# A cross-attention and mixture-of-experts layer: the routed stage with a tile's second product ahead of a later tile's first product, a second PSUM set, and three reorderings in the attention stage

## The chip, the cores and the metric

The kernel is one program on one core of a Trainium2 chip. The metric is device time in microseconds (us). A profiled execution gives a span, from the first to the last instruction, and a trace. TensorE does the matrix products and writes PSUM; VectorE and ScalarE read PSUM; GpSimd (POOL) and SyncE (SP) mainly issue transfers here; POOL also does some copies and small arithmetic. Every engine runs its own list of instructions, and the lists meet at semaphores.

## The reference

Four sequences of 1024 tokens with 1024 features (4096 tokens in all) pass through two residual layers; eight experts of 704 hidden columns, two of them for each token:

```python
# _layernorm: no weights
def xattn(logits, feats, Wq, bq, Wk, bk):
    query = einsum('bnc,dc->bnd', feats, Wq) + bq
    key   = einsum('bnc,dc->bnd', feats, Wk) + bk
    attention = softmax(einsum('bnd,bmd->bnm', query, key), axis=-1)
    return einsum('bln,bmn->blm', logits, attention)

def ffn(x):
    scores = sigmoid(xt @ gate_w.T)
    sel = top_k(scores + expert_bias, 2)
    # rows sorted by expert, each times its score, in bfloat16
    h = silu(ragged_dot(rows, w1)) * ragged_dot(rows, w3)
    routed = ragged_dot(h, w2)
    shared = silu(xt @ sw1.T) * (xt @ sw3.T) @ sw2.T
    return shared.at[tok_idx].add(routed)

x = x + xattn(_layernorm(x), ctx, Wq, bq, Wk, bk)
x = x + ffn(_layernorm(x))
```

## The kernel before, in words

The tokens are 32 tiles of 128 rows (`NT`). The program runs in stages: queries and keys; attention; the shared expert's hidden layer with the routing; the routed stage; the shared expert's second product, where the routed rows are added. Products outside the routed stage are made of float32 values split into a high and a low part, each product being three matmuls.

**Attention stage.** In iteration t, TensorE forms `sums(t)` (line 1562: 48 matmuls, tile t's rows times the attention matrix) and the `energy` of tile t + 10 (6 matmuls). `AHEAD` is 8: tile u = t + 8 is the tile whose attention rows are transposed in iteration t. From tile 9 on that goes by DMA: ScalarE splits the row in two planes (`att_parts`, line 845), SP issues the transposing transfer (`turn_att`, line 493), POOL joins the planes (`join_att`, line 705), ScalarE rounds (`att_high`), and VectorE takes the rest (`att_low`, line 1117). For `sums(t)` VectorE also makes the low part of the input (`x_low`, line 1124); after it VectorE adds (`add_sums`), takes statistics (`sum_stats`), POOL makes the reciprocal deviation (`rstd_sums`, lines 694 to 698) and VectorE normalises (`normal`, line 1158). SP's list in iteration t is `load_xt`, `turn_att`, the stores of the results, and at its end `load_x(t + 2)`, which waits for `normal(t - 1)` and for the store of x1. From t = 24 on the same lists also hold early pieces of the next stage (`load_early`, `early_high`, `early_low`), three per iteration.

**Routed stage.** The planner in the kernel cuts the sorted rows into `ET` = 71 tiles of 128 rows. For tile t, TensorE forms the first product (`routed_up`, line 1694: 8 chunks of three matmuls, into `pc`, both banks, and one bank of `pa`). ScalarE takes silu of the gate columns in two pieces, 192 and 512 columns wide (`routed_silu`, line 1039). VectorE multiplies by the up columns (`routed_product`, line 1442) into `rh`; SP turns `rh` by a transposing transfer into `ht` (`turn_h`, line 607). TensorE forms the second product from `ht` (`routed_down`, line 1706: 12 matmuls into `pb`, both banks). ScalarE copies its left half out (`y_left`, line 1047) and stores it, VectorE copies its right half (`y_right`, line 1450).

Waits: `routed_up(t)` waits for the products of tile t - 1 (`v_rh`), because all tiles use one PSUM set. `routed_down(t)` waits for the turned tile (`d_ht`) and for both copies of tile t - 1's result (`a_y`, `v_y`), because `pb` is there once. All eight PSUM banks are `pa`, `pb`, `pc`, `pd` with two banks each; `pd` and a bank of `pa` are not used in this stage. TensorE's list is up(t), down(t - 2), and so on (lines 1721 to 1728). The lists of the two reading engines are:

```python
            for t in range(ET):            # ScalarE, line 1073
                routed_silu(t)
                if t >= 2:
                    y_left(t - 2)
                    store_y(t - 2)

            for t in range(ET):            # VectorE, line 1475
                routed_product(t)
                if t >= 2:
                    y_right(t - 2)
```

Row tiles are loaded four ahead by SP (`load_g`), expert weights by POOL into three buffers.

Of the kernel before, what the change touches and what calls it, by code (L numbers as in the profile page):

```python
# [20 lines left out]
NT = TOK // P  # L21
# [4 lines left out]
E, HID = 8, 704  # L26
REST = HID - 512
# [22 lines left out]
AHEAD = 8  # L50

BYPE = AHEAD + 1
# [3 lines left out]
def nth(n, ring):  # L56

    return 16 * (n // ring + 1)
# [234 lines left out]
def build(nc, x, xt, ctxt, wqk, bqk, gate_w, ebias, w13, w2, sw13, sw2, out):  # L293
# [10 lines left out]
    with ExitStack() as ctx:  # L304
        s = Sems(ctx, nc)
        m = Mem(nc, ctx)
# [60 lines left out]
        for b in range(NB - 1):  # L367
            for p in range(5 if b == 0 else 3):
                first = len(late)
# [27 lines left out]
        for b in range(NB):  # L397
            for j in range(JT):
                at = (b, j + 2) if b == 0 else (b, j) if b < NB - 1 else (b - 1, ITEMS - 1) if j < 2 else (b, 0)
                dispatched[at] += (JT * b + j,)  # L400

        def last_bank(t):
            return (m.pa, m.pc, m.pb, m.pd)[t % 4]

# [12 lines left out]
        def sync_program(eng):  # L417
# [10 lines left out]
            def load_xt(t):  # L428
                if t >= 2:
                    eng.wait_ge(s.a_xh, t - 1)  # L430
                    eng.wait_ge(s.v_xl, t - 1)
                eng.dma_start(m.xraw[t % 2][:], xt[t]).then_inc(s.d_xt[t % 2], 16)
# [38 lines left out]
            def store_x1(t):  # L471
                eng.wait_ge(s.v_x1, t + 1)
                eng.dma_start(x1_d[t], m.xr[t % 3][:]).then_inc(s.d_x1[t % 3], 16)

            def store_x2p(t):
                eng.wait_ge(s.a_x2p, t + 1)
                eng.dma_start(x2p_d[t], m.x2p[:].rearrange("p h two n -> p h (two n)")).then_inc(s.d_x2p[t % 2], 16)

            def load_early(n):
                if n >= 2:  # L480
                    eng.wait_ge(s.a_s1, n - 1)
                    eng.wait_ge(s.v_s1, n - 1)
                if early[n] == (-1, 0):
                    for t in range(JT):
                        eng.wait_ge(s.d_x2p[t % 2], nth(t, 2))
                if early[n][0] < 0:
                    eng.dma_start(m.pl1[n % 2][:], early_piece(n)[0],
                                  transpose=True).then_inc(s.d_s1[n % 2], 16)
                else:
                    eng.dma_start(m.st1[n % 2][:].rearrange("p (c n) -> p c n", n=P), early_piece(n)[0]).then_inc(  # L490
                        s.d_s1[n % 2], 16)

            def turn_att(u):
                n = u - BYPE
                eng.wait_ge(s.a_atp, n + 1)
                if n >= 1:
                    eng.wait_ge(s.g_attj, n)
                eng.dma_start(m.att_t[:], m.atp[:].rearrange("p two n -> p (two n)"), transpose=True).then_inc(s.d_att, 16)

            for t in range(NT):  # L500
                if t + 2 < NT:
                    load_xt(t + 2)
                if BYPE <= t + AHEAD < NT:
                    turn_att(t + AHEAD)
                if t == 24:
                    eng.wait_ge(s.g_attj, NT - BYPE)
                if t >= 24:
                    load_early(3 * (t - 24))
                if t >= 2:
                    store_x2p(t - 2)  # L510
                if t >= 24:
                    load_early(3 * (t - 24) + 1)
                if t >= 1:
                    store_x1(t - 1)
                if t >= 24:
                    load_early(3 * (t - 24) + 2)
                if 12 <= t + 12 < NT:
                    load_q(t + 12)
                if t % BT == 0 and BT <= t + 2 * BT - 1 and t // BT + 2 < B:
                    load_k(t // BT + 2)  # L520
                if t + 2 < NT:
                    load_x(t + 2)
                if t == 4:
                    eng.wait_ge(s.c_pool, CONSTS)
                    for i in range(IDLE):
                        r = E * REG + i * P
                        eng.dma_start(rows_d[r:r + P, :], m.zeros[:]).then_inc(s.d_idle, 16)
# [139 lines left out]
        def gpsimd_program(eng):  # L667
# [37 lines left out]
            def join_att(u):  # L705
                n = u - BYPE
                eng.wait_ge(s.d_att, 16 * (n + 1))
                if n >= 1:
                    eng.wait_ge(s.v_attl, u)
                eng.tensor_copy(halves(m.att_r), planes(m.att_t)).then_inc(s.g_attj, 1)  # L710

            rstd_rows(0)
            for t in range(NT):
                if t >= 1:
                    rstd_sums(t - 1)
                if BYPE <= t + AHEAD < NT:
                    join_att(t + AHEAD)
                if t + 1 < NT:
                    rstd_rows(t + 1)
            rstd_sums(NT - 1)  # L720
# [91 lines left out]
        def scalar_program(eng):  # L812
# [225 lines left out]

            def routed_silu(t):
                eng.wait_ge(s.p_ru, t + 1)  # L1040
                gates = (m.pc[:, 1, 0:REST], m.pc[:, 0])
                for i, cols in enumerate(PARTS):
                    if t >= 1:
                        eng.wait_ge(s.v_rh, 2 * (t - 1) + i + 1)
                    eng.activation(m.sil[:, cols], gates[i], ACT.Silu).then_inc(s.a_sil, 1)  # L1045
# [45 lines left out]
        def vector_program(eng):  # L1091
# [19 lines left out]
            def inverse(u):  # L1111
                eng.wait_ge(s.a_exp, u + 1)
                if u >= 2:
                    eng.wait_ge(s.a_att, u - 1)
                eng.reciprocal(m.rinv[u % 2][:], m.rsum[u % 2][:]).then_inc(s.v_inv, 1)
# [95 lines left out]
            for t in range(NT):  # L1211
                u = t + AHEAD
                if t >= 1:
                    add_sums(t - 1)
                shift(t)
                if u + 1 < NT:
                    maximum(u + 1)
                if t >= 1:
                    sum_stats(t - 1)
                if u + 1 < NT:  # L1220
                    inverse(u + 1)
                if t >= 24:
                    early_low(3 * (t - 24))
                if t >= 1:
                    normal(t - 1)
                if t >= 24:
                    early_low(3 * (t - 24) + 1)
                if 2 <= t + 1 < NT:
                    x_low(t + 1)
                if u < NT:  # L1230
                    att_low(u)
                if t >= 24:
                    early_low(3 * (t - 24) + 2)
                if t + 1 < NT:
                    row_stats(t + 1)
# [206 lines left out]
            def routed_product(t):  # L1442
                if t >= HR:
                    eng.wait_ge(s.d_ht[t % HR], nth(t - HR, HR))
                ups = (m.pc[:, 1, REST:2 * REST], m.pa[:, 0])
                for i, cols in enumerate(PARTS):
                    eng.wait_ge(s.a_sil, 2 * t + i + 1)
                    eng.tensor_tensor(m.rh[t % HR][:, cols], m.sil[:, cols], ups[i], ALU.mult).then_inc(s.v_rh, 1)  # L1448
# [59 lines left out]
        def tensor_program(eng):  # L1508
# [185 lines left out]
            def routed_up(t, place, up_loaded):  # L1694
                eng.wait_ge(s.g_w, up_loaded)
                eng.wait_ge(s.d_g[t % GR], nth(t, GR))
                if t >= 1:
                    eng.wait_ge(s.v_rh, 2 * t)
                for c in range(DC):
                    for to, first, cols in ((m.pc[:, 0], 0, 512), (m.pc[:, 1, 0:2 * REST], 512, 2 * REST),  # L1700
                                            (m.pa[:, 0], HID + REST, 512)):
                        ins = eng.matmul(to, m.gt[t % GR][:, c, :], m.we[:, bass.ds(place + (c * 2 * HID + first), cols)],  # L1702
                                         start=c == 0, stop=c == DC - 1)
                ins.then_inc(s.p_ru, 1)

            def routed_down(t, place, down_loaded):
                eng.wait_ge(s.g_w, down_loaded)
                eng.wait_ge(s.d_ht[t % HR], nth(t, HR))
                if t >= 1:
                    eng.wait_ge(s.a_y, t)  # L1710
                    eng.wait_ge(s.v_y, t)
                for c in range(HC):
                    for i in (0, 1):
                        ins = eng.matmul(m.pb[:, i], m.ht[t % HR][:, c, :],  # L1714
                                         m.we[:, bass.ds(place + (DC * 2 * HID + c * D + i * 512), 512)], start=c == 0, stop=c == HC - 1)
                ins.then_inc(s.p_dn, 1)
# [3 lines left out]
            before = []  # L1720
            for t in range(ET):
                place, up_loaded, down_loaded = plan_of(t)
                routed_up(t, place, up_loaded)
                if t >= 2:
                    routed_down(t - 2, *before[0])
                before = (before + [(place, down_loaded)])[-2:]
            routed_down(ET - 2, *before[0])
            routed_down(ET - 1, *before[1])
# [75 lines left out]
```

## Time and profile before

| what | us |
|---|---|
| median of 2 runs | 1789.85 (1789.0 to 1790.7) |
| the profiled execution | 1786.88 |
| its span | 1785.3 |
| TensorE busy in the span | 1746.6 (98%) |
| VectorE busy | 790.3 (44%) |
| ScalarE busy | 694.2 (39%) |
| GpSimd busy | 274.2 (15%) |

The granted TensorE clock is given as a share of 2.4 GHz; its mean over the span is 0.994. A busy engine is one that works on an instruction; waiting at a semaphore is idle. The ends of matmuls are modelled in the profile, and neighbouring matmuls overlap in it, so the distance between starts is the better measure of their pace.

### The profile page before, as it was taken

Reading aid. Unit: us, or ns where it says so; the run is one execution under the profiler, and the core shown is the slowest. Engines: PE = TensorE matmul, PEld = TensorE weight load, DVE = VectorE, ACT = ScalarE, POOL = GpSimd, SP = SyncE. Lnnn points to the kernel's source line nnn. Section 1 sums busy time; section 2 is a strip of 40 time slices with the busy share of each in tenths; the row PEclk is TensorE's granted clock in tenths of the full one; section 3 lists DMA queues with packets and bytes.
Section 4 is the critical chain, followed back from the end, with each engine's and each line's share of the span. In section 5 each row is a group of like instructions: output and inputs, shape, how many; then the busy total and the mean of one; then the engine's idle time right before and its main releaser. Section 6 shows DMA issues by size and latency. Waiting matters only on the chain.

```text
span 1785.3 us, 24436 instructions
## 1 busy us (share of the span) xinstructions
PE 1746.6 (98%) x7957; PEld 1243.1 (70%) x7957; DVE 790.3 (44%) x1290; ACT 694.2 (39%) x884; POOL 274.2 (15%) x366
## 2 busy tenths in 40 slices
PE   8889999999999999999999999999999999999998
PEld 6678788877778778778778644444444444688887
DVE  5667788886733223222224122222322232465655
ACT  5666777767465355455352011112211122111010
POOL 0022333331101111111012000000000000222221
PEclk9989999999999999999999999999999999999999
DMA  6459888788655345335335899994799996687775
GB/s 242 158 149 265 237 224 221 214 236 230 214 147 165 100 137 136 106 118 141 107 118 179 174 181 190 202 179 101 149 193 175 183 186 119 214 269 245 258 249 185
DMA packets 337556, 325.78 MB, mean 182 GB/s; under 512 B 257824, under 2 KB 267168, under 8 KB 336544
## 3 DMA queue, kind: packets, MB, share of 16 engines
q1 hardware_dynamic: 307472, 231.14, 50.6%
q0 software_dynamic: 19744, 74.46, 18.6%
q10 hardware_dynamic: 10224, 18.62, 3.1%
q8 instruction: 75, 1.23, 0.3%
q14 instruction: 41, 0.34, 0.1%
HBM read 190.91 MB, written 107.48 MB: 167 GB/s over the span
## 4 chain that ended last, share of the span: by engine, by line
PE 77%; DVE 7%; ACT 5%; issue 5%; DMA 3%; POOL 1%; SPq 0%; ACTq 0%; DVEq 0%; POOLq 0%
PE ps_a L1631 15%; PE ps_b L1631 12%; PE ps_c L1702 12%; PE ps_b L1714 10%; PE ps_a L1702 7%; PE ps_a L1745 3%; PE ps_d L1745 3%; PE ps_b L1745 3%; PE ps_c L1745 3%; DMA att_t<-atp 2%; PE ps_a L1569 2%; DVE keep_nmax L1108 2%; PE ps_b L1569 2%; DVE keep_bs L1134 1%; ACT att L867 1%
## 5 line engine op out<-in xcount | busy, mean ns | idle before, releaser
L1702 PE MATMUL ps_c<-we,rt_gt 128*128 x1136 | 307.8, 353 | 3.9 <-DVE rt_rh L1448 3.9
L1631 PE MATMUL ps_a<-xt,wu 128*128 128x512 f32 x1152 | 266.1, 390 | 0.0
L1631 PEld LDWEIGHTS ps_a<-xt,wu 128*128 128x128 f32 x1152 | 215.6, 188 | 44.7
L1631 PE MATMUL ps_b<-xt,wu 128*128 128x512 f32 x960 | 222.4, 390 | 0.0
L1702 PE MATMUL ps_a<-we,rt_gt 128*128 x568 | 215.3, 379 | 0.0
L1631 PEld LDWEIGHTS ps_b<-xt,wu 128*128 128x128 f32 x960 | 179.6, 188 | 37.7
L1714 PE MATMUL ps_b<-we,rt_ht 128*128 x852 | 195.5, 379 | 2.0 <-DVE rl_y L1454 2.0
L1702 PEld LDWEIGHTS ps_c<-we,rt_gt 128*128 128x128 bf16 x1136 | 111.1, 98 | 111.9 <-issue 5.0
L1045 ACT ACTIVATE rl_sil<-ps_c 128x192 f32<-128x192 f32 (+1 forms) x142 | 58.1, 461 | 285.8 <-PE ps_a L1702 285.8
L1448 DVE TENSOR_TENSOR rt_rh<-rl_sil,ps_c 128x192 bf16<-128x192 f32 x71 | 25.2, 354 | 292.1 <-ACT rl_sil L1045 292.1
L1569 PE MATMUL ps_a<-att,rows_xh 128*128 128x512 f32 x512 | 142.1, 398 | 11.1 <-DVE rows_xl L1126 5.9
L1714 PEld LDWEIGHTS ps_b<-we,rt_ht 128*128 128x128 bf16 x852 | 83.3, 98 | 99.2 <-issue 2.9
L1569 PE MATMUL ps_b<-att,rows_xh 128*128 128x512 f32 x512 | 138.6, 390 | 0.8 <-DVE rows_xl L1126 0.7
L1569 PEld LDWEIGHTS ps_a<-att,rows_xh 128*128 128x128 f32 x512 | 98.1, 193 | 34.0 <-DVE rows_xl L1126 7.0
L1569 PEld LDWEIGHTS ps_b<-att,rows_xh 128*128 128x128 f32 x512 | 95.8, 188 | 21.7 <-DVE rows_xl L1126 2.0
L1702 PEld LDWEIGHTS ps_a<-we,rt_gt 128*128 128x128 bf16 x568 | 55.6, 98 | 66.8
L1071 ACT CAST hsplit_hh<-blocks_hb 128x768 fp32r<-128x768 f32 x28 | 23.4, 834 | 192.4 <-PE ps_a L1745 48.1
L807 POOL DMA_INDIRECT late_yd<-y_d,keep_slot_all x64 | 62.5, 977 | 210.3 <-DVE late_xd L1493 137.7
L1051 ACT CAST rl_y<-ps_b 128x512 bf16<-128x512 f32 x71 | 41.6, 586 | 128.5 <-PE ps_b L1714 128.5
L1244 DVE TENSOR_TENSOR xt<-raw,xt 128x512 fp32r<-128x512 f32 x56 | 38.7, 692 | 102.9 <-ACT xt L988 102.9
L1454 DVE CAST rl_y<-ps_b 128x512 bf16<-128x512 f32 x71 | 49.1, 692 | 78.5 <-PE ps_b L1714 78.5
L1493 DVE TENSOR_TENSOR late_xd<-late_xd,late_yd 128x1024 f32<-128x1024 f32 x64 | 78.1, 1220 | 12.7 <-DMA late_yd<-y_d,keep_slot_all 11.6
(228 smaller groups left out, 2540.4 us busy)
## 6 DMA issues: line engine op xcount, KB each, us to landing
we<-in_w POOLq DMA_DIRECT2D x32, 704.0 KB, 7.5
y_d<-rl_y ACTq DMA_DIRECT2D x71, 256.0 KB, 4.1
rows_xraw<-in_xt SPq DMA_DIRECT2D x32, 512.0 KB, 5.2
rows_xr<-in_x SPq DMA_DIRECT2D x32, 512.0 KB, 3.5
x_d<-rows_xr SPq DMA_DIRECT2D x32, 512.0 KB, 4.1
x2p_d<-rows_x2p SPq DMA_DIRECT2D x32, 512.0 KB, 3.3
hid_xo<-x_d SPq DMA_DIRECT2D x32, 512.0 KB, 3.8
late_xd<-x_d SPq DMA_DIRECT2D x32, 512.0 KB, 4.8
```

The lines of the kernel that those rows point to most:

```text
L807: eng.indirect_dma_start(m.yd[t % 3][:, k], None, y_d, bass.IndirectOffsetOnAxis(ap=m.slot_all[:, k, t:t + 1], axis=0)).then_inc(s.d_yd[t ...
L1045: eng.activation(m.sil[:, cols], gates[i], ACT.Silu).then_inc(s.a_sil, 1)
L1051: eng.copy(m.y[t % 2][:, 0:512], m.pb[:, 0]).then_inc(s.a_y, 1)
L1108: eng.tensor_reduce(m.nmax[u % 2][:], energies(u)[:].rearrange("p h n -> p (h n)"), AX, ALU.max, negate=True).then_inc(s.v_max, 1)
L1244: eng.tensor_tensor(low, late_raw(n), high.bitcast(F32), ALU.subtract).then_inc(s.v_s2, 1)
L1454: eng.tensor_copy(m.y[t % 2][:, 512:], m.pb[:, 1]).then_inc(s.v_y, 1)
L1493: eng.tensor_tensor(m.xd[t % 4][:], m.xd[t % 4][:], m.yd[t % 3][:, k], ALU.add).then_inc(s.v_s, 1)
L1569: ins = eng.matmul(o[:, h], x[t % 2][:, c, :], m.att[b % 2][:, hl, c, h * 512:(h + 1) * 512], start=first and c == 0, stop=last and c == D ...
L1631: ins = eng.matmul(bank[:, i], m.wu[k][:, hw, c, :], xb[:, hx, c, :], start=first and c == 0, stop=last and c == DC - 1)
L1702: ins = eng.matmul(to, m.gt[t % GR][:, c, :], m.we[:, bass.ds(place + (c * 2 * HID + first), cols)], start=c == 0, stop=c == DC - 1)
L1714: ins = eng.matmul(m.pb[:, i], m.ht[t % HR][:, c, :], m.we[:, bass.ds(place + (DC * 2 * HID + c * D + i * 512), 512)], start=c == 0, stop= ...
L1745: ins = eng.matmul(to[:, i], h[:, c, :], w[:, c, i * 512:(i + 1) * 512], start=n == 0, stop=n == len(passes) - 1)
```

## The change

In the routed stage the first products of even and odd tiles go to different PSUM banks (`up_banks`: `pc` and the first bank of `pa`, or `pd` and the second bank of `pa`), `routed_up(t)` waits for the products of tile t - 2 in place of t - 1, and on TensorE `routed_down(t - 2)` stands ahead of `routed_up(t)`. The second product keeps `pb`, and the loops of ScalarE, VectorE and SP in this stage keep their order. In the attention stage SP issues `turn_att` ahead of `load_xt`, POOL runs `join_att` ahead of `rstd_sums`, and VectorE, from t = 24, runs `x_low(t + 1)` ahead of the early pieces and of `normal`.

```diff
+        def up_banks(t):
+
+            return (m.pc, m.pd)[t % 2], m.pa[:, t % 2]
+
...
             for t in range(NT):
+                if BYPE <= t + AHEAD < NT:
+                    turn_att(t + AHEAD)
                 if t + 2 < NT:
                     load_xt(t + 2)
-                if BYPE <= t + AHEAD < NT:
-                    turn_att(t + AHEAD)
...
             for t in range(NT):
+                if BYPE <= t + AHEAD < NT:
+                    join_att(t + AHEAD)
                 if t >= 1:
                     rstd_sums(t - 1)
-                if BYPE <= t + AHEAD < NT:
-                    join_att(t + AHEAD)
...
             def routed_silu(t):
                 eng.wait_ge(s.p_ru, t + 1)
-                gates = (m.pc[:, 1, 0:REST], m.pc[:, 0])
+                pair, _ = up_banks(t)
+                gates = (pair[:, 1, 0:REST], pair[:, 0])
...
+                if t >= 24 and t + 1 < NT:
+                    x_low(t + 1)
                 if t >= 24:
                     early_low(3 * (t - 24))
                 if t >= 1:
                     normal(t - 1)
                 if t >= 24:
                     early_low(3 * (t - 24) + 1)
-                if 2 <= t + 1 < NT:
+                if 2 <= t + 1 <= 24:
                     x_low(t + 1)
...
-                ups = (m.pc[:, 1, REST:2 * REST], m.pa[:, 0])
+                pair, one = up_banks(t)
+                ups = (pair[:, 1, REST:2 * REST], one)
...
             def routed_up(t, place, up_loaded):
                 eng.wait_ge(s.g_w, up_loaded)
                 eng.wait_ge(s.d_g[t % GR], nth(t, GR))
-                if t >= 1:
-                    eng.wait_ge(s.v_rh, 2 * t)
+                if t >= 2:
+                    eng.wait_ge(s.v_rh, 2 * (t - 1))
+                pair, one = up_banks(t)
...
                 place, up_loaded, down_loaded = plan_of(t)
-                routed_up(t, place, up_loaded)
                 if t >= 2:
                     routed_down(t - 2, *before[0])
+                routed_up(t, place, up_loaded)
```

## Rows read from the trace of the kernel before

**Rows 1.** The page, busy time of each engine, share of the span, instructions
```profile
PE 1746.6 (98%) x7957; PEld 1243.1 (70%) x7957; DVE 790.3 (44%) x1290; ACT 694.2 (39%) x884; POOL 274.2 (15%) x366
```

**Rows 2.** Busy time by stretch: us, PE, PEld, DVE, ACT, POOL, clock, DMA share, GB/s
```profile
84.00:442.00 358.00, 344.04 (x1501) 281.79 (x1501) 275.00 (x365) 250.14 (x276) 102.19 (x134) 0.99 0.80 222
...
1024.00:1526.00 502.00, 502.00 (x2462) 240.76 (x2461) 134.57 (x240) 105.12 (x215) 25.45 (x48) 1.00 0.95 167
```

**Rows 3.** The chain that ended last, routed stage: start us, us, what
```profile
1142.21 2.59 PE ps_b L1714 x12
...
1149.55 2.59 PE ps_b L1714 x12
```

**Rows 4.** Timeline of one routed tile: start us, us, engine line [idle before <-releaser]
```profile
1149.17 0.38 PE L1702 MATMUL ps_a<-we,rt_gt 128*128 x1
...
1150.44 0.69 DVE L1448 TENSOR_TENSOR rt_rh<-rl_sil,ps_a 128x512 bf16<-128x512 f32 x1
...
1152.18 0.69 DVE L1454 CAST rl_y<-ps_b 128x512 bf16<-128x512 f32 x1 [1.05 <-PE ps_b L1714]
```

**Rows 5.** Timeline, end of the routed stage (one of two such waits)
```profile
1527.63 2.76 PE L1714 MATMUL ps_b<-we,rt_ht 128*128 x12 [0.98 <-DVE rl_y L1454]
```

**Rows 6.** Timeline, start of the routed stage
```profile
1012.64 1.22 SPq L613 DMA_TRANSPOSE rt_ht<-rt_rh  x1
...
1012.85 0.55 PE L1702 MATMUL ps_c<-we,rt_gt 128*128 x2 [1.86 <-DVE rt_rh L1448]
...
1019.80 0.55 PE L1702 MATMUL ps_c<-we,rt_gt 128*128 x2 [2.02 <-DVE rt_rh L1448]
```

**Rows 7.** The tile rt_ht: its transfers from issue to landing
```profile
DMA to landing us min/median/max: 2.7/4.7/11.6
```

**Rows 8.** Busy time and granted clock in slices of 10 us that hold waits
```profile
50.00:60.00 10.00, 8.14 (x37) 6.44 (x36) 6.69 (x8) 6.44 (x9) 1.07 (x2) 0.83 0.79 265
70.00:80.00 10.00, 7.38 (x30) 6.03 (x31) 4.92 (x8) 7.29 (x10) 1.14 (x3) 0.83 0.27 106
110.00:120.00 10.00, 4.76 (x15) 3.05 (x14) 8.25 (x11) 8.51 (x10) 3.18 (x3) 0.70 0.40 125
190.00:200.00 10.00, 8.16 (x37) 6.48 (x36) 8.40 (x11) 7.86 (x8) 4.03 (x5) 1.00 0.86 247
390.00:400.00 10.00, 7.36 (x33) 5.79 (x32) 6.01 (x10) 5.55 (x6) 4.08 (x5) 1.00 0.83 304
440.00:450.00 10.00, 8.38 (x30) 6.83 (x31) 7.86 (x13) 6.84 (x8) 1.92 (x4) 0.83 0.77 269
1010.00:1020.00 10.00, 6.12 (x31) 2.81 (x29) 2.09 (x4) 1.64 (x4) 0.53 (x1) 1.00 0.46 87
```

**Rows 9.** The chain that ended last, attention stage
```profile
441.62 12.75 PE ps_a L1569 x48
454.37 10.88 PE ps_b L1569 x48
```

**Rows 10.** Lines 1165 (normal), 710 (join) and 498 (turn): ns or us min/median/max
```profile
L1165 DVE TENSOR_SCALAR rows_x<-rows_xr,keep_mv,keep_rstd x32: 806/2990/3120, 113.8 to 490.8; 128x1024 f32<-128x1024 f32 x32
...
L710 POOL COPY att_r<-att_t x23: 2489/2541/3627, 113.7 to 389.3; 128x2048 uint16<-128x2048 uint16 x23
...
DMA to landing us min/median/max: 4.4/6.8/8.5
```

**Rows 11.** TensorE's waits: line, releaser, us in total, times, longest
```profile
PE ps_a L1569 <- DVE rows_xl L1126: 5.9, 2, 3.2
PE ps_a L1569 <- DVE att L1121: 5.3, 3, 2.6
```

**Rows 12.** Timeline around x_low of tile 28
```profile
431.83 1.04 ACT L874 CAST rows_xh<-rows_xraw 128x1024 fp32r<-128x1024 f32 x1
...
440.35 1.22 DVE L1126 TENSOR_TENSOR rows_xl<-rows_xraw,rows_xh 128x1024 fp32r<-128x1024 f32 x1
...
441.62 2.07 PE L1569 MATMUL ps_a<-att,rows_xh 128*128 128x512 f32 x4 [2.69 <-DVE rows_xl L1126]
```

More of the change, by code:

```diff
@@ L1696, in routed_up @@
                 eng.wait_ge(s.d_g[t % GR], nth(t, GR))
-                if t >= 1:
-                    eng.wait_ge(s.v_rh, 2 * t)
+                if t >= 2:
+                    eng.wait_ge(s.v_rh, 2 * (t - 1))
+                pair, one = up_banks(t)
                 for c in range(DC):
-                    for to, first, cols in ((m.pc[:, 0], 0, 512), (m.pc[:, 1, 0:2 * REST], 512, 2 * REST),
-                                            (m.pa[:, 0], HID + REST, 512)):
+                    for to, first, cols in ((pair[:, 0], 0, 512), (pair[:, 1, 0:2 * REST], 512, 2 * REST),
+                                            (one, HID + REST, 512)):
                         ins = eng.matmul(to, m.gt[t % GR][:, c, :], m.we[:, bass.ds(place + (c * 2 * HID + first), cols)],
```

## The prediction

> **What bounds the kernel now.** I read the page's busy line first: TensorE works 1746.6 us of a span of 1785.3 us [rows 1], so all its waits together are 38.7 us, and a change can gain no more than that without taking matmuls away. The stretches say where they lie [rows 2]: the attention stretch 84 to 442 us has 14 us of them, and the routed stretch 1024 to 1526 us has none, TensorE being busy 502.00 of 502.00 us at a granted clock of 1.00. The chain of waits shows the rhythm there [rows 3]: a second product (line 1714) begins every 1149.55 - 1142.21 = 7.34 us and takes 2.59 us, so a first product (line 1702) takes 4.75 us. The routed stage has no wait to win, and the question is what the new order makes TensorE wait for.
>
> The timeline of one tile answers what hides behind what [rows 4]. The last matmul of tile t's first product ends at 1149.17 + 0.38 = 1149.55. ScalarE's silu follows, and VectorE's last product runs from 1150.44 for 0.69 us, to 1151.13. All of that lies beside the second product of tile t-2. When that ends at 1149.55 + 2.59 = 1152.14, VectorE copies y out (line 1454, from 1152.18, 0.69 us) beside the next first product. So each product covers the reading of the other one's PSUM.
>
> **The new order, step by step.** On TensorE the order becomes down(t-2), up(t), down(t-1), up(t+1). The loops of ScalarE and VectorE are as before: silu(t) before y_left(t-2), and routed_product(t) before y_right(t-2). down(t-1) waits on a_y and v_y for the copies of y(t-2), since the second product still has one PSUM tensor, pb. These copies stand behind silu(t) and routed_product(t), which wait for up(t). So y(t-2), finished before up(t) starts, is read only after up(t) ends, and down(t-1) is the very next thing on TensorE. up(t+1) is queued behind it: the second PSUM set would let it run, but TensorE does not get to it.
>
> The wait, from [rows 4]: from the end of up(t) to the start of the 512-column product 1150.44 - 1149.55 = 0.89; the product 0.69; about 0.02 between two VectorE instructions (estimate); the copy 0.69; and from a copy's end to TensorE's next matmul 0.25, since a wait of 0.98 for the copy alone [rows 5] holds the copy's 0.69 and the 0.04 from 1152.14 to 1152.18. Together 2.54 us. ScalarE's y_left runs beside the product and is done sooner. A second way: with no second product between, tiles 1 and 2 waited 1.86 and 2.02 us for the products alone [rows 6]; plus 0.71 for the copy that is 2.57 to 2.73. I take 2.54, with 2.47 (if two VectorE instructions overlap by 0.07) and 2.73 as bounds. It comes once for each of down(1) to down(69), behind up(2) to up(70): 69 x 2.54 = 175.3 us (170 to 188).
>
> The fill and the tail give a little back. Today up(1) and up(2) wait 1.86 and 2.02 us before any second product [rows 6]. Afterwards up(1) follows up(0), which ends at 1012.85 - 1.86 = 1010.99, and ends at about 1015.74. down(0) waits for the turned hidden tile: issued at 1012.64 [rows 6], 4.7 us to landing [rows 7], 1017.34, and 0.15 to start (estimate). up(2) then starts at 1020.08 against 1019.80 now, with one second product already done: 0.28 - 2.59 = -2.3 us. At the end, one of two waits of 0.98 us goes [rows 5], and the last turned tile comes about 0.2 us late. Sum -3.1 us. Within the stage the turn has over 10 us per tile and stays hidden; its longest, 11.6 us [rows 7], could cost about 1 us in single tiles. The weight loads on POOL's queue and the row loads on SP's get a longer period, so they cost nothing.
>
> **What the waits do to the clock.** TensorE's waits have not been free here. In the slices of [rows 8] stand nine waits of 1.8 us or more (the idle part of a slice is 10 minus its PE figure; two slices, from 110 and from 1010 us, hold two each, and those from 70 and 440 us show only the end of theirs). Five are beside a granted clock of 0.70 to 0.83, that is, with part of the time at 1.2 GHz instead of 2.4; four are at 1.00, among them the two in the routed stage. After the wait that ended at 441.62 the next 48 matmuls took 12.75 us against 10.88 [rows 9], so a fall cost 1.87 us. A wait of 2.54 us lies among those where both outcomes occur. I take the share five in nine: 69 x 5/9 x 1.87 = 71.7 us. Bounds: no fall, 0; one after each wait, 69 x 1.87 = 129 us.
>
> **The attention orders.** Three edits, all in the stretch with 14 us of waits.
> On SP turn_att goes ahead of load_xt, so it no longer waits for x_low and starts up to 1.22 us [rows 12] sooner. On POOL join_att goes ahead of rstd_sums. Today the join mostly starts the moment rstd_sums ends, together with VectorE's normal, which then takes 2.99 us (median) instead of 0.81 [rows 10]. The extra 2.2 us is about the join's own 2.54 us. The Trainium skill (SBUF — State Buffer, on the port pair that VectorE and GpSimd share under an exclusive lock) says that the loser waits out the other's instruction; the trace agrees with its 2.99 beside 0.81. Started at the landing, the join mostly misses normal. Against it: rstd_sums now waits for the transfer, and the next turn waits on SP behind load_x, which waits for normal. So a ring of landing 6.8 (at most 8.5), join 2.54, normal 0.81 [rows 10] and about 1.3 us for the POOL and SP steps between (estimate) must fit into TensorE's period of 54 matmuls, 10.88 x 54/48 = 12.2 us. With 6.8 it takes 11.4, with 8.5 it takes 13.1.
> On VectorE, from tile 24, x_low(t+1) goes ahead of early_low and normal. At 440.35 x_low ran although its input was done at 431.83 + 1.04 = 432.87, because the queue in front of it waited for transposes; TensorE lost 2.69 us [rows 12] and 1.87 us of clock. Both should go: -4.6 us.
> Of the waits for x_low the other long one, 3.2 us [rows 11], shrinks by about 2.1 us with the shorter normal, and of the 5.3 us for att_low [rows 11] I count half, -2.6. Together -9 us. Bounds: -19 (all 14 us of waits and about 5 of clock) and +20 (each of 23 turns 0.9 us late).
>
> **Sum.** 175.3 - 3.1 + 71.7 - 9 = +234.9 us on the profiled execution's span of 1785.3: 2020.2. That execution took 1786.88 us, 1.6 us more than its span, and the median of the runs is 3.0 us above it: 2024.8, rounded 2025 us.
>
> **Rivals.**
> A, the waits come but the clock holds: 1785.3 + 175.3 - 3.1 - 9 + 4.6 = 1953 us. For it: the two routed waits of 1.86 and 2.02 us and the one of 2.6 us in the slice from 390 us kept 1.00. Against it: 1.86 us fell in the slice from 50 us.
> B, the clock falls after each wait, or stays low over several: 1953 + 129 = 2082 us. For it: the slice from 110 us, with two waits close together, at 0.70. Against it: four waits without a fall. The Trainium skill (TensorE: Matmul & The Clock Gate, HAM oscillation) describes loops of short bursts of matmuls with a wait in each round, where the clock falls again in every round; by that rule the time would be B's. No stretch of this trace repeats a wait often enough to show it.
> C, not slower: the copies of y(t-2) run during up(t), ahead of silu(t). Then TensorE never waits in the stage: 1785.3 - 3.1 - 9 + 4.6 = 1778 us. It decides from a wait of (36 + 12)/69 = 0.70 us per tile downwards, where 36 us is 2% of the time. Against it: the order of the code, and the x_low that sat 7.5 us ready behind others in VectorE's queue [rows 12]. The Trainium skill (TensorE: Matmul & The Clock Gate, Architectural detail) calls the queues of ScalarE and VectorE strictly first in, first out; by that rule C cannot be, and the trace agrees with the 7.5 us.
> D, the attention ring of 13.1 us binds: +20 us instead of my -9, so 2054 us; it is inside the range.
>
> **How the numbers follow.** My forecast with some falls (1980 to 2060) 0.55, A 0.2, B 0.2, C 0.03, anything else 0.02; D may move any of them. The range takes A and B in, with the bounds of the wait: 1950 to 2085. Two per cent is about what a measurement of this kernel can tell from no change, 36 us; only C ends there: faster 0.01, same 0.03, slower 0.96.
>
> **What would show it.** In the profile after: TensorE idle about 2.5 us before line 1714 in 69 places, released by VectorE's y copy (line 1454), and none before line 1702; a period of 10 to 11 us; y copies that start right behind the products; a granted clock between 0.8 and 0.95 in the routed stretch (1.00 is A, lower is B); in attention the wait near 441 us gone and normal mostly at 0.81 us. The prediction is wrong if the copy of y runs elsewhere than behind the products, if TensorE waits for the turned tile instead, or if the clock behaves as in A or B.

## The result, and the profile after

The changed kernel takes 2005.9 us (median of 2 runs, 2003.0 to 2008.7) against 1789.85: a ratio of 1.122, 95% interval 1.119 to 1.125. The profiled execution took 2003.01 us with a span of 2001.4, which is 216.1 us longer than the span before. Ratios in this document are of fast runs; one run of the last experiment, 1887.65 us at a granted clock of 0.89, was a slow one and enters none of them.

The page of the changed kernel, busy time of each engine:

```profile
PE 1779.3 (89%) x7906; PEld 1247.4 (62%) x7957; DVE 774.1 (39%) x1290; ACT 686.4 (34%) x884; POOL 276.7 (14%) x366
```

TensorE's waits have grown from 38.7 us [rows 1] to 222 us. Its busy time has also grown by 33 us for the same matmuls. About 20 us of that are matmuls that ran slower, and about 12 us are modelled ends of matmuls, which lay under the next matmul before and now lie ahead of a wait; both are worked out below. Line numbers have moved: the first product is now line 1711, the second 1723, VectorE's copy of y 1462, shift 1145, normal 1170, the join 714.

Busy time by stretch of the changed kernel, columns as in [rows 2]:

```profile
84.00:464.20 380.20, 349.54 (x1494) 282.19 (x1493) 264.93 (x364) 247.62 (x274) 101.42 (x134) 0.98 0.73 207
...
1046.00:1741.00 695.00, 527.50 (x2399) 243.94 (x2448) 127.07 (x238) 96.42 (x212) 25.32 (x48) 0.97 0.65 120
```

Two stages lost. The attention stretch, which ended at 442 us before [rows 2], runs to 464 us with 31 us of waits in place of 14. The routed stretch, which had no wait in 502 us, now has 167 us of them in 695 us, and its clock is 0.97.

Waits of TensorE in the changed kernel: line, releaser, us in total, times, longest:

```profile
PE ps_b L1723 <- DVE rl_y L1462: 166.3, 69, 2.6
PE ps_a L1577 <- DVE att L1126: 8.9, 2, 5.6
PE ps_b L1577 <- DVE rows_xl L1131: 8.8, 6, 3.2
```

The first line is the step that the prediction put first: waits before the second product, released by VectorE's copy of y. The 69 of this line are 68 of 2.43 us or a little more and the short one of 0.97 us at the end of the stage; one more of 2.43 us is listed under line 796, on POOL's queue. So the stage has 69 waits of this size. The timeline of one tile shows how one comes about:

```profile
1065.37 0.82 ACT L1050 ACTIVATE rl_sil<-ps_c 128x192 f32<-128x192 f32 x2 [8.64 <-PE ps_a L1711]
...
1066.22 0.69 DVE L1456 TENSOR_TENSOR rt_rh<-rl_sil,ps_a 128x512 bf16<-128x512 f32 x1
1066.83 0.68 DVE L1462 CAST rl_y<-ps_b 128x512 bf16<-128x512 f32 x1
...
1067.76 2.76 PE L1723 MATMUL ps_b<-we,rt_ht 128*128 x12 [2.43 <-DVE rl_y L1462]
```

In [rows 4] the copy came 1.05 us after the product, released by TensorE's second product. Here it starts right behind the product, although the result that it reads had been ready for a whole first product. The chain of the changed kernel gives the rhythm:

```profile
1047.88 2.76 PE ps_b L1723 x12
...
1057.82 2.76 PE ps_b L1723 x12
...
1067.76 2.76 PE ps_b L1723 x12
...
1087.65 2.76 PE ps_b L1723 x12
...
1097.59 4.33 PE ps_b L1723 x12
...
1109.10 0.60 PE ps_b L1723 x2
...
1119.05 2.76 PE ps_b L1723 x12
```

A tile takes 9.94 us in place of 7.34 [rows 3], so the wait costs 2.60 us. That is 0.17 more than the 2.43 us shown idle, because the modelled end of a matmul reaches about 0.16 us past the next start where the next one follows at once, and here it stands before a wait. About one tile in five, like that at 1097.59, takes longer, 11.51 us: its 12 matmuls last 4.33 us in place of 2.76, with the clock at its lower level, 1.2 GHz. The stage has 13 such second products, of 4.25 to 4.33 us; the 13 tiles are 1.49 to 1.57 us longer than the others, 19.7 us in all.

Sum of the routed stage. From the start of its first matmul to the end of its last it takes 721.7 us (1028.54 to 1750.26) in place of 528.1 (1006.06 to 1534.13), 193.7 us more. The waits are 69 x 2.60 = 179.4 us and the clock 19.7 us. The granted clock of 0.97 over 695 us agrees: about 42 us at 1.2 GHz in place of 2.4, half of it lost, 21 us. What is left, 179.4 + 19.7 - 193.7 = 5.4 us, the fill and the tail give back. The attention stage, up to the end of its last matmul, is 22.3 us longer (509.26 in place of 487.01). The other two stages are within 0.3 us of what they were.

### The profile page after: what moved, and what is told of

It is laid out like the page before. It is cut to its first block, busy times and chain, and to the rows that moved or that the text cites. A ratio compares the mean times of both kernels' runs of the same rounds, so it can differ in the third digit from the quotient of the medians.

```text
span 2001.4 us, 24385 instructions
## 1 busy us (share of the span) xinstructions
PE 1779.3 (89%) x7906; PEld 1247.4 (62%) x7957; DVE 774.1 (39%) x1290; ACT 686.4 (34%) x884; POOL 276.7 (14%) x366
## 4 chain that ended last, share of the span: by engine, by line
PE 71%; DVE 9%; issue 8%; ACT 6%; DMA 4%; SPq 2%; POOL 0%; ACTq 0%; DVEq 0%; POOLq 0%
PE ps_a L1639 13%; PE ps_b L1639 11%; PE ps_b L1723 10%; PE ps_a L1711 6%; PE ps_d L1711 5%; PE ps_c L1711 5%; PE ps_a L1754 3%; PE ps_d L1754 3%; PE ps_b L1754 3%; PE ps_c L1754 3%; PE ps_a L1577 3%; PE ps_b L1577 2%; DVE rl_y L1462 2%; ACT rl_sil L1050 2%; DVE keep_nm L1145 2%
## 5 line engine op out<-in xcount | busy, mean ns | idle before, releaser
L1723 PE MATMUL ps_b<-we,rt_ht 128*128 x832 | 214.4, 408 | 169.9 <-DVE rl_y L1462 166.3
L1711 PE MATMUL ps_a<-we,rt_gt 128*128 x548 | 207.7, 379 | 0.0
L1711 PE MATMUL ps_c<-we,rt_gt 128*128 x570 | 154.8, 352 | 0.9
L1711 PE MATMUL ps_d<-we,rt_gt 128*128 x555 | 150.6, 352 | 0.8
L1050 ACT ACTIVATE rl_sil<-ps_c 128x192 f32<-128x192 f32 x72 | 29.5, 461 | 304.9 <-PE ps_a L1711 304.9
L1050 ACT ACTIVATE rl_sil<-ps_d 128x192 f32<-128x192 f32 x70 | 28.7, 461 | 297.2 <-PE ps_a L1711 297.2
L1456 DVE TENSOR_TENSOR rt_rh<-rl_sil,ps_c 128x192 bf16<-128x192 f32 x36 | 12.7, 354 | 285.6 <-ACT rl_sil L1050 285.6
L1456 DVE TENSOR_TENSOR rt_rh<-rl_sil,ps_d 128x192 bf16<-128x192 f32 x35 | 12.4, 354 | 279.1 <-ACT rl_sil L1050 279.1
L1711 PEld LDWEIGHTS ps_c<-we,rt_gt 128*128 128x128 bf16 x576 | 56.3, 98 | 54.5 <-issue 0.3
L1711 PEld LDWEIGHTS ps_d<-we,rt_gt 128*128 128x128 bf16 x560 | 54.8, 98 | 53.0
```

Of the source, the lines that this page charges most:

```text
L1723: ins = eng.matmul(m.pb[:, i], m.ht[t % HR][:, c, :], m.we[:, bass.ds(place + (DC * 2 * HID + c * D + i * 512), 512)], start=c == 0, stop= ...
```

## The experiments

**1. The routed part alone.** Against the changed kernel, the three attention edits are taken back.

```diff
-                if BYPE <= t + AHEAD < NT:
-                    join_att(t + AHEAD)
                 if t >= 1:
                     rstd_sums(t - 1)
+                if BYPE <= t + AHEAD < NT:
+                    join_att(t + AHEAD)
```

(and in the same way turn_att behind load_xt, x_low behind normal)

> The routed part of the change alone, the attention stage in the old order. Theory: in the changed kernel the attention stage costs about 22 us (its first hidden-layer product starts at 512.9 instead of 490.7 us) and the routed stage about 194; so this run takes 2003 - 22 = 1981 us, with 69 waits of 2.43 us before the second product and a routed period of 9.94 us. Rival, the 22 us come from somewhere else than the attention orders: about 2003 us.

Measured: 1980.9 us against 1786.4 for the kernel before on the same chip, a ratio of 1.107, interval 1.104 to 1.111, so +194.5 us. The waits are a little longer than the expected 2.43 us, about 2.5 on average, and most periods lie between 9.97 and 10.10 us:

```profile
PE ps_b L1721 <- DVE rl_y L1460: 168.2, 68, 2.7
```

Ten second products, not 13, last 4.18 to 4.30 us here.

**2. The attention orders alone**, in the kernel before.

```diff
+                if BYPE <= t + AHEAD < NT:
+                    join_att(t + AHEAD)
                 if t >= 1:
                     rstd_sums(t - 1)
-                if BYPE <= t + AHEAD < NT:
-                    join_att(t + AHEAD)
```

(and turn_att ahead of load_xt, x_low ahead of normal from tile 24)

> The three attention orders alone, the routed stage as before. Theory: the join on POOL now runs beside VectorE's shift (128x1 elements), which takes 2.2 us instead of 0.15, and the ring of VectorE and ScalarE that passes through shift turns in 14.4 us instead of 12.3; the span is 1785 + 22 = 1807 us. Rival, the attention loss needs the later stages: 1787 us or less.

Measured: 1809.3 us against 1786.4, a ratio of 1.011, interval 1.008 to 1.015: +22.9 us. The two parts sum to 217.4 us, and the whole change costs 216.0. Nothing beyond 1.4 us is left for an effect of one on the other.

Lines 1165 (normal) and 1140 (shift) in this run, min/median/max in ns, the first to be held against [rows 10]:

```profile
L1165 DVE TENSOR_SCALAR rows_x<-rows_xr,keep_mv,keep_rstd x32: 808/812/816, 117.0 to 514.6; 128x1024 f32<-128x1024 f32 x32
...
L1140 DVE SCALAR_TENSOR_TENSOR keep_nm<-keep_mv,keep_rstd x32: 148/1174/2244, 96.2 to 503.9; 128x1 f32<-128x1 f32 x32
```

Normal is always at 0.81 us, as the prediction wanted. Shift, an operation on one element per partition, now takes up to 2.24 us in place of 0.15; it does so for 16 of the 32 tiles. The timeline of the changed kernel shows beside what:

```profile
369.16 2.51 POOL L714 COPY att_r<-att_t 128x2048 uint16<-128x2048 uint16 x1
369.38 2.24 DVE L1145 SCALAR_TENSOR_TENSOR keep_nm<-keep_mv,keep_rstd 128x1 f32<-128x1 f32 x1
...
371.55 1.21 DVE L1113 TENSOR_REDUCE keep_nmax<-ps_c 128x1 f32<-128x1024 f32 x1
```

The join, set free from rstd_sums, starts right behind rstd_rows, whose result shift reads: the two start together, and shift ends 0.05 us before the join does. Maximum, the next in VectorE's list, comes 2.1 us late. The Trainium skill (SBUF — State Buffer, SBUF: two separate sides) extends the shared lock to VectorE operations with two SBUF inputs, against a GpSimd operation that reads SBUF. Shift has two such inputs, the join reads SBUF, and the 2.24 us agree.

The chain of the changed kernel goes through shift once per tile:

```profile
355.00 2.23 DVE keep_nm L1145
...
369.38 2.24 DVE keep_nm L1145
...
383.77 2.23 DVE keep_nm L1145
```

Between them lie maximum, exponent, scaling, the split in planes, att_high, att_low, row_stats and add_sums on VectorE and ScalarE: a ring, that is, a loop of operations in which each tile's round waits for the round before, of 14.39 us. The chain of the kernel before went round the same ring in 12.30 us:

```profile
234.62 1.29 DVE keep_bs L1134 x2
...
246.92 1.29 DVE keep_bs L1134 x2
```

TensorE's own work per tile is 12.24 us (54 matmuls). So the ring had no slack against TensorE before, and the 2.08 us that shift took more came out in full (14.39 - 12.30 = 2.09).

**3. Shift behind the join.** The attention orders alone, and on VectorE:

```diff
-                shift(t)
                 if u + 1 < NT:
                     maximum(u + 1)
                 if t >= 1:
                     sum_stats(t - 1)
+                shift(t)
```

> The three attention orders alone, and VectorE runs shift(t) behind maximum and sum_stats instead of ahead of them. Theory, the join blocks shift and the whole ring behind it: shift now comes when the join of 2.5 us is over, takes 0.15 us again, the ring falls back from 14.4 to 12.3 us or less, and the 22 us go: 1787 us or a few less. Rival, the loss is the ring over load_x, the turn and the join (as the prediction's D has it): the time stays near 1809 us.

Measured: 1783.6 us against 1787.7, a ratio of 0.998, interval 0.996 to 1.000. The 22.9 us are gone, with the orders of SP and POOL as in run 2. So the ring over load_x and the turn, which the prediction feared, is not the cause. Line 1140 in this run:

```profile
L1140 DVE SCALAR_TENSOR_TENSOR keep_nm<-keep_mv,keep_rstd x32: 104/106/1022, 100.9 to 481.5; 128x1 f32<-128x1 f32 x32
```

**4. The orders of SP and VectorE without POOL's.** As run 2, with join_att left behind rstd_sums.

```diff
             for t in range(NT):
+                if BYPE <= t + AHEAD < NT:
+                    turn_att(t + AHEAD)
                 if t + 2 < NT:
                     load_xt(t + 2)
-                if BYPE <= t + AHEAD < NT:
-                    turn_att(t + AHEAD)
...
+                if t >= 24 and t + 1 < NT:
+                    x_low(t + 1)
```

> The orders of SP (turn_att ahead of load_xt) and of VectorE (x_low from tile 24) alone; on POOL join_att stays behind rstd_sums. Theory, only POOL's order costs: no shift of 2.2 us, normal at 3.0 us as before, and the wait of 2.7 us near 441 us with its slow matmuls is gone: 1780 to 1785 us. Rival, the turn's earlier place on SP costs: over 1790 us.

Measured: 1779.1 us against 1787.7, a ratio of 0.995, interval 0.993 to 0.997: -8.6 us. Its waits of TensorE, against [rows 11]:

```profile
PE ps_a L1571 <- DVE att L1121: 2.9, 3, 1.8
PE ps_a L1571 <- DVE rows_xl L1126: 2.8, 1, 2.8
```

The wait for x_low near 441 us is gone, as is half of those for att_low, although normal stands at 3.0 us again. In the trace the attention stage is 8.6 us shorter than before (478.42 in place of 487.01). So two of the three orders gain about what the prediction gave them, and POOL's order turns the sum round.

**5. The copies of y ahead.** The changed kernel, with the two lists turned:

```diff
             for t in range(ET):
-                routed_silu(t)
                 if t >= 2:
                     y_left(t - 2)
                     store_y(t - 2)
+                routed_silu(t)
...
             for t in range(ET):
-                routed_product(t)
                 if t >= 2:
                     y_right(t - 2)
+                routed_product(t)
```

> The changed kernel, with y_left ahead of routed_silu on ScalarE and y_right ahead of routed_product on VectorE. Theory, the wait is the place of the copy in these two lists: no wait for the copy remains, the clock stays at 1.00 in the routed stage, and the time falls by about 194 us to 1809 us; with the waits gone the turned tile has only about 5.7 us (7.34 less 1.6), so landings above that may cost up to 20 us more. Rival, the second product in front waits for the turned tile or the clock stays low in any order: above 1900 us.

Measured: 1831.2 us, a ratio to the kernel before of 1.024, interval 1.019 to 1.029. So the 216 us fall to 45. No wait for the copy is left, which shows the cause. Expected were 1809 us, or up to 20 us more for turned tiles that land late, and a clock that holds; the clock did not hold everywhere. In the trace the attention stage is 15.6 us longer than before (502.63 in place of 487.01; only 13 of the shifts are long here), and the routed stage still 28.9 us (557.0 in place of 528.1), with these waits before the second product:

```profile
PE ps_b L1723 <- issue: 24.5, 17, 6.3
PE ps_b L1723 <- DMA rt_ht<-rt_rh: 2.6, 2, 1.9
```

Behind three of these 19 waits the second product lasts 4.1 to 4.5 us, as at the lower clock; the stretch from 1040 to 1560 us has a clock of 0.99. One of the waits, and the transfer of the turned tile that it needs (line 617, issued at 1362.9):

```profile
1371.20 2.76 PE L1723 MATMUL ps_b<-we,rt_ht 128*128 x12 [2.54 <-issue]
```

```profile
L617 SPq DMA_TRANSPOSE rt_ht<-rt_rh x1: 1596/1596/1596, 1362.9 to 1362.9; - x1
...
DMA to landing us min/median/max: 8.1/8.1/8.1
```

1362.9 + 8.1 = 1371.0: TensorE starts 0.2 us after the landing. It is so in all 19, with 0.19 to 0.24 us. Between 1040 and 1490 us the landings behind waits take 6.0 to 11.9 us. The order with the second product in front leaves the turn 7.34 - 1.6 = 5.7 us. The kernel before leaves it 12.9, as in the tile of [rows 4], whose turn is issued at 1151.16 and whose second product starts at 1164.08, so that its longest landing of 11.6 us [rows 7] stayed hidden. The changed kernel leaves 10.8, with 9.7 us as its longest.

**6. One PSUM set.** The kernel before with only the order changed:

```diff
                 place, up_loaded, down_loaded = plan_of(t)
-                routed_up(t, place, up_loaded)
                 if t >= 2:
                     routed_down(t - 2, *before[0])
+                routed_up(t, place, up_loaded)
```

> The kernel before with the second product in front, but with one PSUM set for the first products, which wait for the products of the tile before. Theory: that wait is over by the time the copy of y is done, so the second set gives nothing in the steady state: a period of 9.94 us and 1981 us as with the routed part alone, up to 4 us more from the fill. Rival, the second set pays for part of the order: over 2000 us.

Measured: 1981.5 us in one run, against 1980.9 with the second set. In this order the second set gives nothing in the steady state that one run shows: when the copy of y is done, so are the products that stand in front of it. It takes away only a wait of 1.9 us for the products at the start of the stage, which this run has and the changed kernel has not.

**7. A shorter wait.** The routed part alone, with only y_right ahead of routed_product.

```diff
             for t in range(ET):
-                routed_product(t)
                 if t >= 2:
                     y_right(t - 2)
+                routed_product(t)
```

> The routed part of the change alone, with y_right ahead of routed_product on VectorE; y_left stays behind routed_silu on ScalarE. Theory: the wait remains, now released by ScalarE's copy: 0.74 us to the copy's start, 0.59 us of copy, 0.25 us to TensorE, 1.58 us instead of 2.46; no clock falls at that length; period 9.1 us; 1981 - 69 x 0.85 - 20 = 1902 us. Rival, VectorE's copy alone makes the wait: about 1790 us.

Measured: 1910.1 us in one run. Waits, and the clock of the routed stretch:

```profile
PE ps_b L1721 <- ACT rl_y L1056: 111.5, 66, 1.7
```

```profile
1020.00:1640.00 620.00, 504.07 (x2380) 236.92 (x2426) 131.86 (x235) 95.67 (x210) 25.39 (x48) 1.00 0.71 135
```

The wait is now ScalarE's, 1.69 us long where 1.58 was expected, and the clock does not fall: all second products of the stage last 2.76 us.

**8. A longer wait.** The routed part alone, with VectorE copying all of y and ScalarE none of it (its waits and counts go too).

```diff
-                eng.tensor_copy(m.y[t % 2][:, 512:], m.pb[:, 1]).then_inc(s.v_y, 1)
+                eng.tensor_copy(m.y[t % 2][:], m.pb[:].rearrange("p h n -> p (h n)")).then_inc(s.v_y, 1)
```

> The routed part of the change alone, with VectorE copying all 1024 columns of y and ScalarE none. Theory for the wait: the copy is 1.2 us instead of 0.7, so the wait before the second product is about 2.95 us instead of 2.46, which alone gives 1981 + 69 x 0.5 = 2016 us. For the clock: if falls stay at one in five or six waits the time is 2016 us; if the share of waits with a fall grows with the wait's length, each further fall adds about 1.6 us, up to 2108 us. I expect more than half of the waits to have one.

Measured: 2117.0 us in one run, above the upper end of what was expected. Waits, and the clock of the routed stretch:

```profile
PE ps_b L1717 <- DVE rl_y L1457: 206.1, 70, 3.2
```

```profile
1046.00:1850.00 804.00, 605.50 (x2323) 259.62 (x2368) 159.21 (x232) 62.80 (x141) 23.43 (x45) 0.84 0.51 99
```

The waits are 2.96 us long, 0.46 us more than in run 1. That is 32 us in 69 tiles, but the time rises by 136. The other 104 us are the clock's, on top of the ten falls of run 1 (about 15 us): some 119 us, 1.7 us per tile. All 69 second products behind such a wait last 4.04 to 5.30 us, so the clock was low behind every one. The stages outside the routed one take what they take in run 1 to within 1.5 us, so the loss lies in this stage alone.

**9. What can be kept.** The kernel before with the second PSUM set in the old order of the products, and with the orders of SP and VectorE of run 4.

```diff
-                if t >= 1:
-                    eng.wait_ge(s.v_rh, 2 * t)
+                if t >= 2:
+                    eng.wait_ge(s.v_rh, 2 * (t - 1))
+                pair, one = up_banks(t)
...
```

(the readers take the banks of up_banks as in the change)

> The kernel before with the second PSUM set but the old order of the products, and with the orders of SP and VectorE (as the run with those two orders alone). Theory: in the old order the copies of y and the products each have cover, so no wait comes back; the second set takes away only the two waits of 1.86 us at the start of the routed stage, 3.7 us: 1775 us, against 1787 before. Rival, the second set costs something in the steady state: a routed period over 7.34 us and more than 1779 us.

Measured: 1775.4 us against 1787.4, a ratio of 0.993, interval 0.991 to 0.996. It is faster than the kernel before by 12 us. That is less than 2%, but its interval excludes 1. In the trace 8.7 us of it lie in the attention stage, as in run 4, and 3.0 in the routed stage: the two waits for the products at its start [rows 6], 3.9 us, are gone, and one of 1.2 us has come. The intervals of this run and of run 4 overlap, so the gain of the routed stage rests on the trace alone.

## Why the prediction came out as it did

The forecast was 2025 us and the measured time 2006. The range held it, and the largest term was right; but two of the other three were off by 52 and by 31 us, one up and one down. That the sum came within 19 us is luck in this part.

- The wait behind the copies of y: right in place, cause and count. Forecast 2.54 us and 175.3 in all; measured 2.60 us per tile and 179.4. Two small errors nearly cancel here: the copy starts 0.08 us before the end of the product in front of it, where 0.02 us after it had been estimated, and the sum counts from the modelled end of the first product, 1149.55 in [rows 4], while the next product had started at 1149.39: 2.54 - 0.10 + 0.16 = 2.60. Run 5 shows that the place in the two lists is the cause, and with it that rival C would need those lists turned.
- Fill and tail: forecast -3.1 us, measured -5.4. The first turned tile landed after 2.8 us and not after the median of 4.7, and TensorE did not wait for it.
- The clock: right in kind, mis-sized. The share of five in nine was taken from single waits of 1.8 to 3.5 us thrown together, and the price of 1.87 us from the attention stage. Measured were 13 falls in 69 waits at about 1.5 us, 19.7 us in place of 71.7. That is nearer to rival A's nothing than to the forecast. The granted clock of 0.97 lies above the 0.8 to 0.95 that was to be seen. The runs show what the share hid: no fall at 1.69 us (run 7), 13 in 69 at 2.43 us, 69 in 69 at 2.96 us (run 8). But length is not all: run 1, with 2.46 to 2.66 us in nearly all its waits and a period that varies a little, has only ten in 69. What decides between them stays open. Rival B's price came about only with the longer wait. The Trainium skill (TensorE: Matmul & The Clock Gate, HAM oscillation) describes loops in which the clock falls again in every round. Run 8 agrees with it; the changed kernel, with 13 rounds in 69, does not.
- The attention orders: wrong in sign. Forecast -9 us, measured +22.9 (run 2). The step that failed is "Started at the landing, the join mostly misses normal". It does miss normal, but it was not asked what it hits in its place: shift, which is on the ring that paces the stage. The other two orders gained 8.6 us (run 4) where about 7 had been given to them. All 16 long shifts stand in the chain of the changed kernel; 16 x 2.08 = 33 us less the 8.6 is 25, near the 22.9 measured. Rival D had the size, 20 us, and the wrong ring: run 3 keeps its order on SP and POOL and loses nothing.

Errors by term, against the profiled span (234.9 us forecast, 216.1 measured): +4 for the wait, -52 for the clock, +31 for attention, -2 for fill and tail; together the -19 us.

Of what was to be seen in the profile, TensorE's waits, their releaser, the mean period (10.2 us), the copies right behind the products and normal at 0.81 us were there. Before line 1711 stand 1.6 us of idle in all, as good as none. The run with VectorE's order shows that the wait near 441 us goes; in the changed kernel, waits of 5.6 and 3.3 us for att_low had come instead.

## What to carry to other kernels

When an operation moves on one engine, read the lists of the engines that free its buffers: a copy that was ready early is worth nothing behind an operation that waits for the next step, and a second buffer helps only on the side that has it. When a copy on POOL is moved off one VectorE operation, ask which operation it will meet next, and whether that one is on the ring that paces the stage; a one-element operation can be the costliest to hit. A repeated short wait of TensorE has to be priced twice, once as a wait and once for the clock; in these runs the second price went from nothing at 1.69 us of wait to 1.7 us per tile at 2.96.

## What the runs showed of the hardware that was not expected

- A VectorE operation on 128x1 elements took 2.24 us in place of 0.15 beside POOL's 2.51 us copy: the small operation paid nearly the whole of the large one.
- The clock's answer to a wait repeated every 9 to 13 us goes from nothing at 1.69 us of wait to a fall every time at 2.96. At 2.43 us it fell in a steady rhythm, nearly always at every fifth tile, at a cost of 1.49 to 1.57 us each.
- With no wait for the copy left in front of it, the second product waited 19 times for the turned tile, 27.1 us in all: the transfers have a median of 4.7 us, as before, but some take up to 11.9.
